# Eight small networks in a row on eight cores: first loads split and reordered, one mask on another engine, two banks for the last outputs

## The chip, the cores and the metric

One Trainium2 chip, all 8 cores. Each core computes two of the sixteen samples from start to end, with no traffic between cores. The time is device microseconds of the slowest core, the median of the runs. TensorE is PE below, VectorE DVE, ScalarE ACT, GpSimd POOL, SyncE SP.

## The reference

Four layers, each an attention block and a feed-forward block with a residual sum, for x of 128 tokens by 128 channels per sample and a context of 120 keys:

```python
x = x + window_attention(ctx, layernorm(x), lens, places, W_a, W_c)    # L0
x = x + ffn0(layernorm(x))      # 8 experts of 512, two chosen, gelu, bias, then a layer norm
x = x + heads(layernorm(x), ctx, ctx, tau, delta, ...)                 # L1, 16 heads
x = x + ffn1(layernorm(x))      # 16 gated experts of 64 and a shared one
x = x + heads(layernorm(x), ...)                                       # L2
x = x + ffn2(layernorm(x))      # 8 experts of 512, relu, bias
x = x + heads(layernorm(x), ...)                                       # L3
x = x + ffn3(layernorm(x))      # 8 experts of 512, gelu

# window attention: mask = (idx < max(p - 16, 0)) | (idx > min(p + 16, len))
# score = where(mask, -1e9, q W_a k);  align = softmax(score) * exp(-(idx - p)^2 / 128)
# out = tanh(concat(align @ ctx, q) @ W_c.T)
# experts: comb = softmax weights of the two best, zero elsewhere
# out = sum over e of comb[e] * (act(x @ W1[e] + b1[e]) @ W2[e])
```

## The kernel before

Everything is float32, a sample is one tile of 128x128, and a product of 128x128 by 128x128 appears as two matmul instructions in the trace. All 8 experts of a feed-forward layer are computed for both samples; the routing only weighs them. For each expert e of a layer, four products `hidden` fill one of two banks (psH, by e % 2), ACT writes the gelu or relu of that bank into hT[e % 2], four products `out` sum up in the single bank psY, and DVE adds comb[e] times psY to x (`add_expert`, L1172). `out(e)` waits on the count `y_added` until the addition of e - 1 has read psY (L1422 and after).

The order of the work of each engine isn't written out. `steps()` (from L74) lists all steps with a cost, the steps that they follow and a rank, the arrivals of the loads among them as dates; `plan()` (L418) sets them one after the other, each time the step whose start plus 0.03 us times its due number is least. The due numbers stand in the table URGENCY (L261), one for each step. `kept_warm()` (L461) adds products of zeros where PE would be idle early. Each engine then runs its own list, in that order, and waits on semaphores; an engine can't pass a waiting step.

The loads: SP issues x, the weights waT and wcT of the window attention, the lengths, the keys' weights of the first head layer (heads0), the first expert's weights, small, the second expert's, keyrows, two biases, and then the other experts as the table MOE0_FROM cuts them (L69): experts 2 and 3 as one load of 1 MB, 4 and 5, 6 and 7. `hidden` of the first expert of a load waits for that load (L1403). After these come the other heads, gated_w and moeB (layer 2), and moeA again (layer 3) once layer 0 has used it. ACT issues two loads: contexts with the identity matrix (ctx_in), and iota with the places (places_in).

The start, for each sample g: DVE makes mean and variance of x, POOL the inverse root, DVE subtracts the mean, PE transposes (`window_front`), multiplies (`window_scores`), DVE scales the scores and adds the mask (`window_shift`, L1061), ACT the exponential, DVE `window_align`, PE and ACT `window_align` and `window_mix`, ACT the tanh, DVE adds to x. The mask (`window_mask`, L1042 to L1047) is three operations of DVE for each sample on `window_tables`, which needs places and lengths. ACT's Gelu table is loaded by `gelu_table` (L919) after both samples' exponentials. After that, layer 0's experts run for sample 0, and then for sample 1.

The places in attention that the prediction speaks of: `maxima` (L1110) are two reductions m_pad on DVE for each of the six turns of attention; `gates`, `silu`, `up` and `weigh` are the gated layer's steps.

## Time and profile before

| | us |
|---|---|
| median of the runs | 173.23 (173.21 to 173.46) |
| profiled execution, its own time | 173.8 |
| its span, slowest core (core 2) | 172.0 |
| spans of the other cores | 170.0 to 171.5 |
| PE busy on core 2 | 160.5 (93%) |
| ACT, DVE, POOL busy on core 2 | 91.9, 85.1, 41.7 |

The page is that of the slowest core of one execution. A span runs from a core's first to its last instruction; 1.8 us of the profiled time lie around it. Matmuls overlap in PE's pipeline, so a busy share of 93% says that PE has no long gaps, and not that it runs at its peak. The granted TensorE clock was at its full level (2.4 GHz) on all cores, 0.996 to 1.000 of it on average.

### The profile page before, as it was taken

To read this page: it belongs to the slowest core of one execution; us is meant where nothing else is said; L and a number is where in the kernel's file an instruction comes from. 1 tells how busy PE (TensorE), PEld (TensorE's weight loads), DVE (VectorE), ACT (ScalarE), POOL (GpSimd) and SP (SyncE) were. 2 spreads that over 40 slices of the span, in tenths; PEclk is the share of its full clock that TensorE was granted. 3 is DMA by queue.
4 is the path that set the end of the run, shared out by engine and by line. 5 is a ranking of instruction groups with operands and counts; after the bars stand their busy time and mean duration, and the time that the engine had idled before them with its cause. 6 is when DMAs were issued, how large, how long until landed. Compare 5 with 4: busy or idle time off the path is not lost.

```text
span 172.0 us, 4870 instructions; the slowest of 8 cores (170.0 to 172.0 us)
## 1 busy us (share of the span) xinstructions
PE 160.5 (93%) x1852; PEld 149.3 (87%) x1852; DVE 85.1 (49%) x272; ACT 91.9 (53%) x245; POOL 41.7 (24%) x124
## 2 busy tenths in 40 slices
PE   7988699999999788989999999999999999999993
PEld 7867599999989767778889999999988899999992
DVE  2983122547336986578765626334543462442111
ACT  2666576564898351324756454665656427724240
POOL 8224733540004730214066000330001500022000
PEclk9999999999999999999999999999999999999999
DMA  5899999799910998000000000000000000000000
GB/s 138 213 263 341 323 307 366 264 322 312 328 72 0 358 293 330 6 4 0 4 0 0 4 4 0 0 2 4 4 0 6 0 0 4 0 4 15 0 4 15
DMA packets 3942, 18.52 MB, mean 108 GB/s; under 512 B 704, under 2 KB 2128, under 8 KB 3152
## 3 DMA queue, kind: packets, MB, share of 16 engines
q1 hardware_dynamic: 3632, 17.97, 32.1%
q8 instruction: 15, 0.25, 0.6%
q10 hardware_dynamic: 288, 0.25, 0.5%
q14 instruction: 7, 0.06, 0.1%
HBM read 18.09 MB, written 0.13 MB: 106 GB/s over the span
## 4 chain that ended last, share of the span: by engine, by line
PE 70%; DVE 8%; DMA 6%; issue 5%; SPq 5%; ACT 4%; POOL 1%; ACTq 0%; DVEq 0%; POOLq 0%
PE psY L1230 27%; PE psH L1230 24%; PE psS L1230 16%; DMA moeA<-in_moe 6%; SPq L678 3%; PE psM L1230 1%; DVE m_pad L1110 1%; ACT hT L965 1%; DVE gated_h L1203 1%; DVE gated_h L1195 1%; ACT probs L914 1%; ACT L965 1%; PE psH L1462 1%; SPq L700 1%; ACT L914 1%
## 5 line engine op out<-in xcount | busy, mean ns | idle before, releaser
L965 ACT ACTIVATE hT<-psH,small 128x128 f32<-128x128 f32 x128 | 36.4, 370 | 26.0 <-PE psH L1230 20.1
L1230 PE MATMUL psY<-moeA,hT 128*128 128x128 f32 x256 | 36.0, 280 | 1.2 <-ACT hT L965 0.6
L1230 PE MATMUL psH<-xnT,moeA 128*128 128x128 f32 x256 | 34.2, 277 | 1.9 <-DMA moeA<-in_moe 1.5
L1230 PEld LDWEIGHTS psY<-moeA,hT 128*128 128x128 f32 x256 | 31.4, 191 | 3.0 <-ACT hT L965 1.1
L1230 PEld LDWEIGHTS psH<-xnT,moeA 128*128 128x128 f32 x256 | 31.3, 192 | 2.3 <-DMA moeA<-in_moe 1.8
L1172 DVE SCALAR_TENSOR_TENSOR x<-psY,comb,x 128x128 f32<-128x128 f32 x32 | 11.2, 349 | 26.8 <-PE psY L1230 24.2
L763 POOL TENSOR_TENSOR rstd_experts<-mv_experts,half 128x1 f32<-128x1 f32 x8 | 4.5, 558 | 65.2 <-DVE mv_experts L1014 65.2
L961 ACT ACTIVATE hT<-psH 128x512 f32<-128x512 f32 x16 | 9.6, 597 | 16.8 <-PE psH L1230 14.9
L1230 PE MATMUL psY<-moeB,hT 128*128 128x128 f32 x128 | 18.2, 280 | 0.0
L1230 PE MATMUL psH<-xnT,moeB 128*128 128x128 f32 x128 | 17.5, 277 | 0.0
L1230 PEld LDWEIGHTS psY<-moeB,hT 128*128 128x128 f32 x128 | 15.9, 191 | 0.6 <-ACT hT L965 0.2
L1230 PEld LDWEIGHTS psH<-xnT,moeB 128*128 128x128 f32 x128 | 15.8, 192 | 0.3 <-issue 0.2
L1110 DVE TENSOR_REDUCE m_pad<-psS 128x8 f32<-128x960 f32 x12 | 13.4, 1151 | 4.2 <-PE psS L1230 4.2
L914 ACT ACTIVATE probs<-psS 120x1024 f32<-120x1024 f32 x12 | 11.7, 1020 | 5.2 <-PE psS L1230 5.1
L1172 DVE SCALAR_TENSOR_TENSOR acc<-psY,comb,acc 128x128 f32<-128x128 f32 x14 | 4.9, 348 | 16.3 <-PE psY L1230 15.9
L1230 PE MATMUL psH<-xnT,gated_w 128*128 128x128 f32 x80 | 10.6, 282 | 1.7 <-DVE gated_h L1203 1.4
L1230 PEld LDWEIGHTS psH<-xnT,gated_w 128*128 128x128 f32 x80 | 9.5, 191 | 2.5 <-DVE gated_h L1203 1.9
L1230 PE MATMUL psH<-still 128*128 128x128 f32 x44 | 8.2, 341 | 1.0 <-DVE still L995 1.0
L1119 DVE RECIPROCAL rden<-psS 128x128 f32<-128x128 f32 x6 | 5.7, 956 | 6.3 <-PE psS L1230 6.3
L740 POOL TENSOR_TENSOR keys_of<-keys_of,keyrows 128x240 f32<-128x240 f32 x12 | 8.1, 695 | 2.9 <-ACT keys_of L905 2.9
L1230 PEld LDWEIGHTS psH<-still 128*128 128x128 f32 x44 | 7.4, 251 | 1.2 <-DVE still L995 1.0
L1230 PE MATMUL psS<-q_shift,keys_of 21*120 21x128 f32 x192 | 6.9, 280 | 0.3 <-DVE q_shift L1115 0.3
(172 smaller groups left out, 229.0 us busy)
## 6 DMA issues: line engine op xcount, KB each, us to landing
moeB<-in_moe SPq DMA_DIRECT2D x1, 4096.0 KB, 17.9
moeA<-in_moe SPq DMA_DIRECT2D x1, 4096.0 KB, 17.0
moeA<-in_moe SPq DMA_DIRECT2D x3, 1024.0 KB, 12.2
gated_w<-in_gated SPq DMA_DIRECT2D x1, 1920.0 KB, 19.9
heads<-in_heads SPq DMA_DIRECT2D x3, 516.0 KB, 13.9
moeA<-in_moe SPq DMA_DIRECT2D x2, 512.0 KB, 10.6
heads<-in_heads SPq DMA_DIRECT2D x3, 256.0 KB, 15.4
first<-in_first SPq DMA_DIRECT2D x1, 192.0 KB, 4.0
```

The source lines that it names most:

```text
L678: queue.dma_start(buf[:, lo:hi], t[name][:, lo:hi]).then_inc(s[done], 16)
L700: sp.dma_start(b2_0[0:E8, :], t["b2_0"]).then_inc(s["b2_in"], 16)
L740: pool.tensor_tensor(keys_of[w][:, cols], keys_of[w][:, cols], keyrows[:, 0:GK], ALU.add).then_inc(s["k_done"], 1)
L763: pool.tensor_tensor(rstd[kind][:, cols], mv[kind][:, cols, 1], half[:, cols], ALU.pow).then_inc(s[f"{kind}_rstd"], 1)
L914: act.activation(probs[:, n * 8 * P:(n + 1) * 8 * P], psS[0:KEYS, 2 * n:2 * n + 2, :].rearrange("p j c -> p (j c)"), ACT.Exp, scale=SCALE) ...
L961: act.activation(dst[:, :], bank, ACT.Gelu).then_inc(s["h_ready"], 1)
L965: last = act.activation(dst[:, cols], bank[:, cols], ACT.Relu if i == 2 else ACT.Gelu, bias=b1)
L1110: dve.reduce_max(m_rows, psS[:, rows_of, 0:NJ * KEYS].rearrange("p r (j k) -> p r j k", k=KEYS), AX_X).then_inc(s["max_ready"], 1)
L1119: dve.reciprocal(rden[:, :], ps_den).then_inc(s["rden_ready"], 1)
L1172: dve.scalar_tensor_tensor(acc_of(i, g), ps_y, comb[g][:, e:e + 1], xa[g][:, :] if i == 0 and e == 0 else acc_of(i, g), ALU.mult, ALU.add) ...
L1195: dve.scalar_tensor_tensor(gated_h[:, cols], silu[:, (n % 2) * 2 * P:(n % 2 + 1) * 2 * P], 1.0, psH[:, c % 2, 0:2 * P], ALU.add, ALU.mult) ...
L1230: return pe.matmul(o, l, r, start=start, stop=stop)
```

## The change

x is loaded as two loads, one for each sample, both on SP (the second in the place of the lengths), each with its own semaphore. ACT issues places first, then the lengths, which were on SP, then contexts with the identity. Experts 2 and 3 of layer 0 come as two loads of half a megabyte. The second sample's mask is made on POOL, with four operations and one more buffer, and DVE's second shift waits for it. In the last turn (layer 3, second sample) odd experts' outputs go to bank psS in the place of psY, and `out(e)` waits for the addition of e - 2; expert 1 waits for the attention's last use of that bank. The dates and dependencies in `steps()` follow, and nearly all due numbers of URGENCY are new: of 591 entries before and 588 after, 577 differ. All orders may therefore differ.

```diff
-MOE0_FROM = (0, 1, 2, 4, 6, E8)
+MOE0_FROM = (0, 1, 2, 3, 4, 6, E8)
...
-    for name, at in (("start", 0.9), ("x", 3.75), ("ctx", 4.5), ("wa", 4.9), ("places", 4.8), ("wc", 6.0), ("lens", 4.8), ("heads0", 9.3), ("moe0_0", 11.0), ("small", 11.8), ("moe0_1", 13.2),
-                     ("keyrows", 14.0), ("b2", 14.2), ("moe0_2", 16.8), ("moe0_3", 19.8), ("moe0_4", 23.0), ("wq0", 25.2), ("heads1", 26.7), ("heads2", 28.7), ("gated", 36.3),
+    for name, at in (("start", 0.9), ("x0", 3.4), ("x1", 5.0), ("ctx", 4.7), ("wa", 4.9), ("places", 3.9), ("wc", 6.0), ("lens", 4.0), ("heads0", 9.3), ("moe0_0", 11.0), ("small", 11.8), ("moe0_1", 13.2),
+                     ("keyrows", 14.0), ("b2", 14.2), ("moe0_2", 15.5), ("moe0_3", 17.6), ("moe0_4", 20.2), ("moe0_5", 23.4), ("wq0", 25.2), ("heads1", 26.7), ("heads2", 28.7), ("gated", 36.3),
...
-        mask = add("vector", "window_mask", g, cost=0.93, after=[tables], rank=r)
+        mask = add("pool" if g else "vector", "window_mask", g, cost=1.5 if g else 0.93, after=[tables], rank=r)
...
-                out[e] = add("tensor", "out", *a, e, k, cost=0.223, rank=4, after=[gelu[e], first_acc.get(e - 1), chain["y"] if e == 0 else None])
+                out[e] = add("tensor", "out", *a, e, k, cost=0.223, rank=4, after=[gelu[e], first_acc.get(e - 2 if i == 3 and g == G - 1 and e > 1 else e - 1) if e != 1 or i < 3 or g < G - 1 else None, chain["y"] if e == 0 else None])
...
 URGENCY = {
...
-    ('scalar', 'gelu', 3, 1, 5): 8, ('scalar', 'gelu', 3, 1, 6): 25, ('scalar', 'gelu', 3, 1, 7): 6, ('scalar', 'gelu_table'): 7,
...
-    ('scalar', 'window_keys', 1): 3, ('scalar', 'window_tanh', 0): 9, ('scalar', 'window_tanh', 1): 0, ('scalar', 'window_values'): 6,
...
+    ('scalar', 'gelu', 3, 1, 7): 2, ('scalar', 'gelu_table'): 6, ('scalar', 'heads_front', 0, 0): 1, ('scalar', 'heads_front', 0, 1): 27,
...
+    ('scalar', 'window_keys', 1): 21, ('scalar', 'window_tanh', 0): 25, ('scalar', 'window_tanh', 1): 25, ('scalar', 'window_values'): 3,
...
+        def ps_out(i, g, e):
+            return psS[:, 0, 0:P] if last_turn(i, g) and e % 2 else ps_y
...
+        def last_turn(i, g):
+            return i == 3 and g == G - 1
...
-            sp.dma_start(x[:, :], t["x"]).then_inc(s["x_in"], 16)
+            sp.dma_start(tok(x, 0), tok(t["x"], 0)).then_inc(s["x_in0"], 16)
             load(sp, first, "first", FIRST["waT"].start, FIRST["wcT"].stop, "wa_in")
-            sp.dma_start(lens_i[:, :], t["lens"]).then_inc(s["lens_in"], 16)
+            sp.dma_start(tok(x, 1), tok(t["x"], 1)).then_inc(s["x_in1"], 16)
...
+            def window_mask(g):
+                cols, pos = slice(g * KEYS, (g + 1) * KEYS), first[:, FIRST["iota"]]
+                pool.wait_ge(s["places_in"], 16)
+                pool.wait_ge(s["tables_ready"], 1)
+                pool.tensor_scalar(outside[:, cols], pos, w_lo[:, g:g + 1], None, ALU.is_lt)
+                pool.tensor_scalar(outside_hi[:, :], pos, w_hi[:, g:g + 1], None, ALU.is_gt).then_inc(s["mask_step"], 1)
+                pool.wait_ge(s["mask_step"], 1)
+                pool.tensor_tensor(outside[:, cols], outside[:, cols], outside_hi[:, :], ALU.add).then_inc(s["mask_step"], 1)
+                pool.wait_ge(s["mask_step"], 2)
+                pool.tensor_scalar(outside[:, cols], outside[:, cols], 0.0, MASKED, ALU.is_gt, ALU.mult).then_inc(s["mask_ready"], 1)
...
+            load(act, first, "first", FIRST["iota"].start, FIRST_N, "places_in")
+            act.dma_start(lens_i[:, :], t["lens"]).then_inc(s["lens_in"], 16)
             load(act, first, "first", FIRST["ctxT"].start, FIRST["ident"].stop, "ctx_in")
-            load(act, first, "first", FIRST["iota"].start, FIRST_N, "places_in")
...
+                if g:
+                    dve.wait_ge(s["mask_ready"], 1)
...
-                    if n:
-                        pe.wait_ge(s["y_added"], n)
+                    if last_turn(i, g) and e == 1:
+                        pe.wait_ge(s["project_done"], HEAD_LAYERS * G)
+                    elif n:
+                        pe.wait_ge(s["y_added"], n - 1 if last_turn(i, g) and e else n)
...
-                last = mm(ps_y, hT[e % 2][:, k * P:(k + 1) * P], w2_chunk(i, e, k), start=k == 0, stop=k == HC - 1)
+                last = mm(ps_out(i, g, e), hT[e % 2][:, k * P:(k + 1) * P], w2_chunk(i, e, k), start=k == 0, stop=k == HC - 1)
```

## Rows read from the trace of the kernel before

**Rows 1.** Page: span, busy us (share) xinstructions of PE, chain's shares by line.

```profile
span 172.0 us, 4870 instructions; the slowest of 8 cores (170.0 to 172.0 us)
...
PE 160.5 (93%) x1852; PEld 149.3 (87%) x1852; DVE 85.1 (49%) x272; ACT 91.9 (53%) x245; POOL 41.7 (24%) x124
...
PE psY L1230 27%; PE psH L1230 24%; PE psS L1230 16%; DMA moeA<-in_moe 6%; SPq L678 3%; PE psM L1230 1%; DVE m_pad L1110 1%; ACT hT L965 1%; DVE gated_h L1203 1%; DVE gated_h L1195 1%; ACT probs L914 1%; ACT L965 1%; PE psH L1462 1%; SPq L700 1%; ACT L914 1%
```

**Rows 2.** The view of all cores: span and granted clock of each.

```profile
core 5: 171.2 us, clock 1.000
core 6: 171.5 us, clock 1.000
```

**Rows 3.** PE's timeline, core 2: start, us, engine, line, operation, tiles, count [idle before].

```profile
14.00 2.03 PE L1230 MATMUL psH<-xnT,moeA 128*128 128x128 f32 x16
...
19.16 0.71 PE L1230 MATMUL psH<-xnT,moeA 128*128 128x128 f32 x4 [1.53 <-DMA moeA<-in_moe]
...
22.17 0.83 PE L1230 MATMUL psH<-xnT,moeA 128*128 128x128 f32 x6
```

**Rows 4.** PE timeline of core 6, from h0 to h4.

```profile
14.31 2.03 PE L1230 MATMUL psH<-xnT,moeA 128*128 128x128 f32 x16
...
21.66 0.94 PE L1230 MATMUL psH<-xnT,moeA 128*128 128x128 f32 x6 [0.64 <-DMA moeA<-in_moe]
```

**Rows 5.** PE timeline of core 4, from h0 to h4.

```profile
13.62 2.03 PE L1230 MATMUL psH<-xnT,moeA 128*128 128x128 f32 x16
...
20.20 0.94 PE L1230 MATMUL psH<-xnT,moeA 128*128 128x128 f32 x6
```

**Rows 6.** PE timeline of core 5, from h0 to h4.

```profile
14.44 2.03 PE L1230 MATMUL psH<-xnT,moeA 128*128 128x128 f32 x16
...
21.28 0.94 PE L1230 MATMUL psH<-xnT,moeA 128*128 128x128 f32 x6
```

**Rows 7.** Timeline of core 2 at the end: last gelu, last product.

```profile
167.01 0.60 ACT L961 ACTIVATE hT<-psH 128x512 f32<-128x512 f32 x1 [1.25 <-PE psH L1230]
...
168.46 1.13 PE L1230 MATMUL psY<-moeA,hT 128*128 128x128 f32 x8 [0.59 <-DVE x L1172]
```

**Rows 8.** Timelines at the end, core 6 and then core 4: last product.

```profile
167.97 1.13 PE L1230 MATMUL psY<-moeA,hT 128*128 128x128 f32 x8 [0.59 <-DVE x L1172]
...
166.51 1.13 PE L1230 MATMUL psY<-moeA,hT 128*128 128x128 f32 x8 [0.59 <-DVE x L1172]
```

**Rows 9.** Timeline of core 2, start: ACT's two loads, first sample's chain.

```profile
0.72 0.90 ACTq L678 DMA_DIRECT2D first<-in_first  x2
...
5.29 0.30 PE L1250 MATMUL psH<-first,gated_h 128*128 128x128 f32 x1
...
6.22 0.48 PE L1230 MATMUL psM<-gated_h 128*128 128x120 f32 x2
...
7.05 0.34 DVE L1061 SCALAR_TENSOR_TENSOR gated_h<-psM,rstd_window,outside 128x120 f32<-128x120 f32 x1
```

**Rows 10.** Timeline of core 5 at the start: the first work on x.

```profile
4.71 0.29 DVE L1011 BATCH_NORM_STATS2 stats_window<-x 128x6 f32<-128x128 f32 x1 [2.83 <-DMA x<-in_x]
```

**Rows 11.** Groups by line and shape, POOL: busy us, mean ns | idle before.

```profile
L775 POOL TENSOR_TENSOR x<-x,heads 128x128 f32<-128x128 f32 x6 | 2.7, 454 | 2.9 <-DVE xq L1020 2.9
```

**Rows 12.** Timeline of core 2: ACT's table load, and the second sample's x.

```profile
11.13 1.28 ACT L919 ACT_TABLE_LOAD   x1
...
14.93 0.29 DVE L1073 TENSOR_TENSOR x<-x,gated_h 128x128 f32<-128x128 f32 x1
```

**Rows 13.** Windows, core 2: us, PE PEld DVE ACT POOL, clock, DMA share, GB/s.

```profile
9.00:14.00 5.00, 4.20 (x27) 3.49 (x28) 3.49 (x16) 3.29 (x9) 0.93 (x2) 1.00 0.99 288
14.00:20.00 6.00, 4.13 (x34) 3.71 (x34) 2.12 (x10) 3.63 (x12) 4.24 (x18) 1.00 0.99 323
```

**Rows 14.** DMA issues by line, core 2: tile, queue, count, KB, us to landing.

```profile
first<-in_first ACTq DMA_DIRECT2D x1, 61.0 KB, 4.2
```

**Rows 15.** The page's costliest groups: the reductions of the attention's maxima.

```profile
L1110 DVE TENSOR_REDUCE m_pad<-psS 128x8 f32<-128x960 f32 x12 | 13.4, 1151 | 4.2 <-PE psS L1230 4.2
```

More of the change, by code:

```diff
@@ L96, in steps @@
         r = 0 if g == 0 else 5
-        stats = add("vector", "window_stats", g, cost=0.45, after=[arrive["x"]], rank=r)
+        stats = add("vector", "window_stats", g, cost=0.45, after=[arrive[f"x{g}"]], rank=r)
         root = add("pool", "window_root", g, cost=0.55, after=[stats])
@@ L274 @@
-    ('pool', 'weights', 1, 1): 22, ('pool', 'weights', 2, 0): 4, ('pool', 'weights', 2, 1): 26, ('pool', 'weights', 3, 0): 22,
-    ('pool', 'weights', 3, 1): 20, ('pool', 'window_root', 0): 9, ('pool', 'window_root', 1): 2, ('pool', 'zero_values'): 10,
-    ('scalar', 'comb', 0, 0): 28, ('scalar', 'comb', 0, 1): 27, ('scalar', 'comb', 2, 0): 12, ('scalar', 'comb', 2, 1): 10,
-    ('scalar', 'exp', 0, 0, 0): 4, ('scalar', 'exp', 0, 0, 1): 11, ('scalar', 'exp', 0, 1, 0): 12, ('scalar', 'exp', 0, 1, 1): 27,
@@ new lines @@
+    ('tensor', 'out', 3, 0, 3): 2, ('tensor', 'out', 3, 0, 4): 13, ('tensor', 'out', 3, 0, 5): 22, ('tensor', 'out', 3, 0, 6): 14,
+    ('tensor', 'out', 3, 0, 7): 21, ('tensor', 'out', 3, 1, 0): 16, ('tensor', 'out', 3, 1, 1): 19, ('tensor', 'out', 3, 1, 2): 17,
+    ('tensor', 'out', 3, 1, 3): 26, ('tensor', 'out', 3, 1, 4): 9, ('tensor', 'out', 3, 1, 5): 21, ('tensor', 'out', 3, 1, 6): 17,
+    ('tensor', 'out', 3, 1, 7): 15, ('tensor', 'output', 0, 0, 0): 27, ('tensor', 'output', 0, 0, 1): 3, ('tensor', 'output', 0, 1, 0): 24,
@@ new lines @@
+    ('tensor', 'queries', 1, 0): 17, ('tensor', 'queries', 1, 1): 2, ('tensor', 'queries', 2, 0): 9, ('tensor', 'queries', 2, 1): 10,
+    ('tensor', 'scores', 0, 0): 7, ('tensor', 'scores', 0, 1): 6, ('tensor', 'scores', 1, 0): 16, ('tensor', 'scores', 1, 1): 19,
+    ('tensor', 'scores', 2, 0): 18, ('tensor', 'scores', 2, 1): 7, ('tensor', 'shift', 0, 0): 11, ('tensor', 'shift', 0, 1): 4,
+    ('tensor', 'shift', 1, 0): 14, ('tensor', 'shift', 1, 1): 23, ('tensor', 'shift', 2, 0): 3, ('tensor', 'shift', 2, 1): 4,
@@ L410 @@
+    ('vector', 'window_mask', 0): 11, ('vector', 'window_shift', 0): 5, ('vector', 'window_shift', 1): 18, ('vector', 'window_stats', 0): 24,
+    ('vector', 'window_stats', 1): 25, ('vector', 'window_tables'): 13,
 }
@@ L538, in build @@
         outside = sb("outside", [P, GK])
+        outside_hi = sb("outside_hi", [P, KEYS])
         gauss = sb("gauss", [P, GK])
@@ L1171, in add_expert @@
                 dve.wait_ge(s["comb_ready"], turn_f(i, g) + 1)
-                dve.scalar_tensor_tensor(acc_of(i, g), ps_y, comb[g][:, e:e + 1], xa[g][:, :] if i == 0 and e == 0 else acc_of(i, g),
+                dve.scalar_tensor_tensor(acc_of(i, g), ps_out(i, g, e), comb[g][:, e:e + 1], xa[g][:, :] if i == 0 and e == 0 else acc_of(i, g),
                                          ALU.mult, ALU.add).then_inc(s["y_added"], 1)
```

291 lines of the change are left out of this document (143 added, 148 removed).

## The prediction

> **What bounds the kernel now.** I read the page first: TensorE (PE) is busy for 160.5 of 172.0 us, and its lines carry most of the chain that ended last; the only transfer in that chain is the load of the first experts' weights, moeA, with 6% [rows 1]. So anything off PE's path is worth nothing, and the question is where PE waits. Then the view of all cores: the spans run from 170.0 to 172.0 us [rows 1, 2], for one program with one order, and the time is that of the slowest core.
>
> The timelines say where those 2 us arise. Call h0 the first expert's first product of feed-forward layer 0, h4 that of expert 4, out7 the last product of the kernel. From h4 to out7 core 4 takes 166.51 - 20.20 = 146.31 us, core 6 167.97 - 21.66 = 146.31, core 2 168.46 - 22.17 = 146.29 [rows 3 to 5, 7, 8]. Whatever differs between cores has happened by h4. And from h0 to h4 core 4, which shows no wait for weights there, takes 20.20 - 13.62 = 6.58 us [rows 5]; against that, core 2 takes 8.17 (1.59 more: PE waits 1.53 at 19.16 for moeA, the load of experts 2 and 3), core 6 takes 7.35 (0.77 more: it waits 0.64 at h4 for the load of experts 4 and 5), core 5 takes 6.84 (0.26 more) [rows 3, 4, 6]. So each core's end is its h0, plus 6.58, plus its wait for weights, plus a constant. At the kernel's end there is one more wait on all cores: the last product starts 0.59 us late, because DVE must first take the one before it out of the shared bank psY [rows 7, 8].
>
> **The profiled execution and the runs.** Its time is 173.8 for a span of 172.0, so 1.8 lies around it; the median of the runs is 173.23. Core 2's wait is the longest there; core 6's 171.5 + 1.8 = 173.3 is where the median lies. I take it that a usual run is set by a core like 5 or 6, and that 1.53 us on core 2 was more than usual.
>
> **The change part by part.**
>
> *Last odd outputs in another bank.* In the last turn out(e) no longer waits for the addition of e-1. Only out7 waits today, since in the other steps a hidden product stands between. After the edit out7 waits for its gelu (167.01 + 0.60 = 167.61 us on core 2) and for PE's own queue; with up to 0.18 for the handover it starts at 167.6 to 167.8 where it now starts at 168.46 [rows 7]: 0.7 us gained, 0.59 (the wait itself) to 0.85 as bounds. Next is the addition of expert 7, which still has to follow that of 6, and 6's is over before out7 ends. The row is the same on all cores [rows 8], so this term doesn't depend on who is slowest. The borrowed bank is psS, which the attention leaves free before the last layer: no new wait.
>
> *Experts two and three (of 0 to 7) as two loads of half a megabyte.* h2 then waits for half as many bytes. In the stretch where these loads land the core moves 323 GB/s [rows 13], so 0.52 MB are 1.6 us: core 2's wait of 1.53 at h2 goes. What is late next: expert 3 at the old date of the pair, and h4, whose load is as large as before and lies behind the same bytes. On core 6 h4 can't start before 21.66, split or not. But with h2 earlier PE can do an output product (0.9 us) before h4 instead of after it, and the wait becomes work. Whether it does is the order's choice. The plan's own dates put experts 4 and 5 at 20.2 us and expert 2 at 15.5, which leaves room for three outputs by then, where before expert 2 was dated 16.8. I therefore count the waits at h2 and h4 as filled: 1.59 on core 2, 0.77 on core 6, 0.26 on core 5. One more issue on SP is hidden behind a queue that is full. Bounds of this part on the core that sets the time: all of it, or nothing, or a loss of 0.4: the stretch in which the half-megabyte loads land shows 288 GB/s against 323, both at a DMA share of 0.99 [rows 13], and 1.05 MB at 288 take 0.39 us longer.
> The Trainium skill, "DMA: Bandwidth & Descriptors", section Bandwidth, speaks against this edit: it asks for transfers of at least 1 MiB and fits a fixed 2.0 us to each. By that, an estimate from the page, the second half would cost 2.0 more and the forecast would be some 173.9. The rows speak against paying it in full: 0.99 of the DMA engines' time is taken at either size, so the fixed part of one load lies under the bytes of another.
>
> *x by sample; places and lengths ahead of contexts.* The first sample's chain is x, statistics, transpose (5.29), scores (6.22), shift with mask (7.05), and so on to h0 at 14.00 [rows 3, 9]. Half of x saves about 0.25 us where x is late (core 5, whose DVE starts at 4.71 [rows 10]). The transpose also needs the contexts' load, which holds the identity: it moves from first to third on ACT's queue. Today the second of that queue, issued at about 1.2, lands 4.2 us later, so at 5.4 [rows 9, 14], and the transpose starts at 5.29: with the third in that place it is some 0.1 to 0.4 late. On the other side the first mask is made before the scores come: DVE starts the shift at 7.05, while the scores ended at 6.22 + 0.48 = 6.70 [rows 9], so at most 0.35 is gained. Bounds -0.5 to +0.4, and I take -0.1, nearest to core 5's x, since that core has the latest h0.
>
> *Second mask on Pool.* Four steps there; an addition of 128x128 takes Pool 454 ns [rows 11], so about 1.8 us in Pool's queue, after the two roots and before the key pairs. The second sample's x is added at 14.93 on core 2 [rows 12], after h0, and PE has eight experts of the first sample to do before it needs the second's. So that chain is hidden behind h0 to h7; what the edit takes from DVE lay in gaps. Zero, and if Pool were 2 us late, zero as well, apart from rival 2.
>
> *The due times.* Almost every entry of URGENCY differs (577), so the order beyond some 22 us can't be read off by hand. I count nothing and carry a bound: the chain holds reductions m_pad of 1.15 us each [rows 1, 15], and one more or one fewer of them on the chain is 1.15 either way.
>
> **Sum.** Core 5: 171.2 - 0.26 - 0.7 - 0.1 = 170.1. Core 6: 171.5 - 0.77 - 0.7 = 170.0. Core 2: 172.0 - 1.59 - 0.7 = 169.7. The slowest is 170.1, and with 1.8 around it the profiled time would be 171.9, 1.9 under its own 173.8. The runs' median loses less, 173.23 - 171.9 = 1.3, as core 2's long wait was hardly in it. **Forecast 171.9 us**, own range 171.3 to 172.5.
>
> **The rivals.**
> 1. *The wait only moves to h4.* The order keeps h4 ahead of the outputs, or the half loads land later. Then core 6 keeps its 0.77: 171.5 - 0.7 + 1.8 = 172.6, and with 0.39 later weights 173.0; core 2, whose next load isn't seen to land before 22.17 [rows 3], would keep its span but for the end: 172.0 - 0.7 + 1.8 = 173.1. For it: h4's load isn't touched, and cores 5 and 6 wait there today. Against: PE would have a ready product in hand.
> 2. *No change: the Gelu table load of ACT slips ahead of the first sample's tanh.* It takes 1.28 us [rows 12] and follows the second sample's exp, which now comes earlier. h0 is late by 1.28 on every core: core 5 comes to 170.1 + 1.28 + 1.8 = 173.2. For it: the due time of that tanh went from 9 to 25, the table's from 7 to 6. Against: the plan prices that load.
> 3. *Slower: the new order lets PE wait on DVE in the first attention and the gated layer.* Two reductions m_pad per attention turn compete on DVE with the gated products. Each that comes ahead of a product PE has nothing else to do for costs 1.15. One more eats the gain (173.1), from the second on the kernel is slower: 171.9 + 2.3 = 174.2. For it: DVE is on the chain there already. Against: the old order has the same freedom.
> 4. *Better than forecast: one such reduction fewer on the chain*, 170.8.
>
> **How the numbers follow.** A measurement of this kernel tells about 0.2% from no change, 0.35 us, so "same" is 172.9 to 173.6. Chances: forecast 0.50; rival 1 (172.6 to 173.1) 0.18, of which 0.04 falls into "same"; rival 2 0.08, same; rival 3 0.14, slower; rival 4 0.10. Faster 0.50 + 0.14 + 0.10 = 0.74, same 0.04 + 0.08 = 0.12, slower 0.14. The range from 170.7 to 173.4 takes in all but rival 3 and edges of the others. The likeliest sign holds most, so no second range is needed.
>
> **What would show it.** In the profile after: out7 starts under 0.2 us after its gelu (right), or still after an addition (wrong). The wait at h2 for moeA is gone on all cores; a wait at h4 of over 0.3 with an output product behind it is rival 1. The spans of the cores lie closer than 2.0 us. A later table load in front of the tanh is rival 2. If the stretch from h4 to out7 isn't about 0.7 shorter plus the output products moved ahead of h4, the due times did it, and m_pad on the chain tells which way. The prediction is wrong if the slowest core's loss sits outside these places.

## The result and the profile after

The changed kernel takes 174.45 us (median of 12 runs, 173.98 to 175.88) beside 173.36 for the kernel before on the same chip: ratio 1.0069, 95% interval 1.0049 to 1.0090. It is slower by 0.7%, where 0.8% faster was forecast. The profiled execution took 174.23 us. Medians and ratios, here and below, leave out single executions (193 to 197 us) in which some cores show a mean granted clock near 0.82.

The page of the kernel after, on its slowest core, which is core 0: span, busy times, chain by line.

```profile
span 172.3 us, 4871 instructions; the slowest of 8 cores (170.3 to 172.3 us)
...
PE 161.6 (94%) x1848; PEld 149.7 (87%) x1848; DVE 85.5 (50%) x269; ACT 89.7 (52%) x243; POOL 44.0 (26%) x128
...
PE psH L1253 25%; PE psY L1253 21%; PE psS L1253 16%; DMA first<-in_first 3%; ACT hT L985 2%; PE psM L1253 2%; ACT probs L934 2%; POOL rstd_experts L771 1%; DVE m_pad L1133 1%; ACT keys_of L925 1%; DVE xa L1040 1%; DVE gated_h L1226 1%; PE psM L1408 1%; DVE gated_h L1218 1%; ACT L943 1%
```

Beside [rows 1] one thing has changed places: moeA, the load of the first experts' weights, had 6% of the chain and is gone; the load of contexts and identity (`first<-in_first`) has come in with 3%. The view of all cores, after:

```profile
core 0: 172.3 us, clock 0.990
...
core 2: 172.2 us, clock 1.000
core 3: 170.4 us, clock 1.000
```

The spread is as wide as before [rows 1, 2], and it now arises ahead of h0. PE's timeline of core 0 (first transpose, first scores, zero products, transpose of the second sample, h0), then the same places of core 3, with h4 at its end:

```profile
6.86 0.33 PE L1273 MATMUL psH<-first,gated_h 128*128 128x128 f32 x1 [1.99 <-DMA first<-in_first]
...
7.78 0.79 PE L1253 MATMUL psM<-gated_h 128*128 128x120 f32 x2
...
9.65 1.49 PE L1253 MATMUL psH<-still 128*128 128x128 f32 x6
10.93 0.39 PE L1273 MATMUL psY<-first,gated_h 128*128 128x128 f32 x1
...
15.87 2.03 PE L1253 MATMUL psH<-xnT,moeA 128*128 128x128 f32 x16
```

```profile
6.11 0.33 PE L1273 MATMUL psH<-first,gated_h 128*128 128x128 f32 x1 [0.91 <-DMA first<-in_first]
...
7.02 0.48 PE L1253 MATMUL psM<-gated_h 128*128 128x120 f32 x2
...
8.01 0.83 PE L1253 MATMUL psH<-still 128*128 128x128 f32 x6
9.10 0.30 PE L1273 MATMUL psY<-first,gated_h 128*128 128x128 f32 x1 [0.26 <-DVE gated_h L1061]
...
13.99 2.03 PE L1253 MATMUL psH<-xnT,moeA 128*128 128x128 f32 x16
...
21.25 1.06 PE L1253 MATMUL psH<-xnT,moeA 128*128 128x128 f32 x8
```

Two things are to be seen. First, the transpose waits for contexts: it starts at 5.61 to 6.86 us on the eight cores, where it started at 4.89 to 5.73 before (core 2: 5.29 [rows 9]). Second, on core 0 the same products take nearly twice as long as on core 3 behind it (scores 0.79 against 0.48 us, six zero products 1.49 against 0.83), so that h0 comes 15.87 - 6.86 = 9.01 us behind the transpose, against 7.88 on core 3. Four cores (3, 4, 5, 7) took 7.88 or 7.89, the other four 8.75 to 9.41; in the kernel before it was 8.43 to 9.07. h0 lies at 13.60 to 15.87; before it lay at 13.42 to 14.44. No core waits for weights at h2 or h4 any more, which is why moeA left the chain. On four cores h0 is past 15, and the weights have landed by then. On the other four (h0 at 13.60 to 14.50) h4 comes 7.26 to 7.28 behind h0 instead of 6.58 [rows 5], with three output products ahead of it instead of two.

From h0 on, core 3 takes 154.00 us to the end of the last product. Before, core 4, which shows no wait for weights, took 166.51 + 1.13 - 13.62 = 154.02 [rows 5, 8]. So behind h0 nothing was won either, although the end itself does what was predicted. The timeline of core 3 at the end, last gelu and last product:

```profile
166.18 0.60 ACT L981 ACTIVATE hT<-psH 128x512 f32<-128x512 f32 x1 [0.30 <-PE psH L1253]
...
166.93 1.06 PE L1253 MATMUL psS<-moeA,hT 128*128 128x128 f32 x8
```

The last product starts 0.15 us after its gelu, in the other bank, and the wait of 0.59 of [rows 7, 8] is gone. Somewhere between h0 and the end as much was lost as was gained there.

### The profile page after: what moved, and what is told of

The parts are those of the page before. It is cut to its first block, busy times and chain, and to the rows that moved or that the text cites. A ratio compares the mean times of both kernels' runs of the same rounds, so it can differ in the third digit from the quotient of the medians.

```text
span 172.3 us, 4871 instructions; the slowest of 8 cores (170.3 to 172.3 us)
## 1 busy us (share of the span) xinstructions
PE 161.6 (94%) x1848; PEld 149.7 (87%) x1848; DVE 85.5 (50%) x269; ACT 89.7 (52%) x243; POOL 44.0 (26%) x128
## 4 chain that ended last, share of the span: by engine, by line
PE 66%; issue 12%; DVE 8%; ACT 7%; DMA 3%; POOL 3%; ACTq 1%; DVEq 0%; POOLq 0%
PE psH L1253 25%; PE psY L1253 21%; PE psS L1253 16%; DMA first<-in_first 3%; ACT hT L985 2%; PE psM L1253 2%; ACT probs L934 2%; POOL rstd_experts L771 1%; DVE m_pad L1133 1%; ACT keys_of L925 1%; DVE xa L1040 1%; DVE gated_h L1226 1%; PE psM L1408 1%; DVE gated_h L1218 1%; ACT L943 1%
## 5 line engine op out<-in xcount | busy, mean ns | idle before, releaser
L1253 PE MATMUL psY<-moeA,hT 128*128 128x128 f32 x224 | 31.0, 280 | 0.6 <-ACT hT L985 0.3
L1253 PEld LDWEIGHTS psY<-moeA,hT 128*128 128x128 f32 x224 | 27.3, 191 | 2.0 <-ACT hT L985 0.8
L1195 DVE SCALAR_TENSOR_TENSOR x<-psY,comb,x 128x128 f32<-128x128 f32 x28 | 9.7, 347 | 26.4 <-PE psY L1253 24.3
```

The lines of the kernel that those rows point to most:

```text
L1195: dve.scalar_tensor_tensor(acc_of(i, g), ps_out(i, g, e), comb[g][:, e:e + 1], xa[g][:, :] if i == 0 and e == 0 else acc_of(i, g), ALU.mul ...
L1253: return pe.matmul(o, l, r, start=start, stop=stop)
```

## The experiments

The differences given below are against the median of the kernel before on the chip of the same set of runs (173.51, 173.47, 173.73 and 173.34 us, in the order of the sets). A mean span is that of all eight cores over the runs of a kernel; before it is 171.0 us, the slowest core's 171.5 to 171.9. The ratios aren't the quotients of the medians and differ from them by up to 0.17%, some 0.3 us. Theory A was that the contexts landing last make the loss; theory B, that the newly planned order makes it.

| run | what it is | us | ratio, 95% interval |
|---|---|---|---|
| e4 | before + the bank | 172.64 | 0.9955 [0.9934, 0.9976] |
| e5 | before + the two loads of experts 2, 3 | 173.38 | 0.9990 [0.9967, 1.0013] |
| e7 | before + both | 172.96 | 0.9949 [0.9929, 0.9969] |
| e16 | before + the mask on Pool | 173.52 | 1.0008 [0.9988, 1.0029] |
| e14 | before + x in halves | 174.23 | 1.0041 [1.0022, 1.0061] |
| e15 | before + places ahead of contexts | 174.12 | 1.0051 [1.0022, 1.0079] |
| e10 | before + all new loads of the start | 175.08 | 1.0076 [1.0048, 1.0103] |
| e1 | after, contexts first | 176.07 | 1.0160 [1.0119, 1.0201] |
| e2 | after, lengths last | 174.87 | 1.0104 [1.0068, 1.0140] |
| e3 | after, more zero products | 174.87 | 1.0082 [1.0051, 1.0113] |
| e9 | after, loads of before | 174.36 | 1.0059 [1.0039, 1.0079] |
| e8 | after, contexts second on SP | 173.63 | 1.0016 [0.9992, 1.0040] |
| e11 | e8 with nine zero products | 173.81 | 1.0006 [0.9991, 1.0022] |
| e12 | after, order of before from h0 on | 174.01 | 1.0018 [0.9993, 1.0043] |
| e13 | e12 + e8 + nine zero products | 173.10 | 0.9980 [0.9957, 1.0003] |
| e17 | e12 + e8 + three zero products | 172.75 | 0.9952 [0.9928, 0.9975] |

**e1, contexts first again.**

```diff
+load(act, first, ctxT..ident, "ctx_in")
 load(act, first, iota..FIRST_N, "places_in")
 act.dma_start(lens_i, lens)
-load(act, first, ctxT..ident, "ctx_in")
```

> The kernel after, but ACT issues contexts first, then places, then lengths; order of all engines as after. Theory A (late contexts): PE's first transpose starts at 4.8 to 5.4 us on every core where it now starts at 5.6 to 6.9, no core's first products run at half pace, from that transpose to the first expert's first product (h0) it takes about 7.9 us, so h0 is at 12.9 to 13.7 (now 13.6 to 15.9), and the rest is unchanged at 156.4: slowest span about 170.2, time 171.9 to 172.4, ratio to the kernel before 0.992 to 0.995. Theory B (the new due times are what costs): h0 moves, but the slowest span stays over 171.8 and the time at 174. Theory C (it is the split of x or Pool's mask): the first transpose is early, yet h0 stays at 14.5 or later on some cores.

It came to 176.07, 1.6 us worse than the change. The transpose is indeed at 4.98 to 5.04 on all cores, but what follows is later, with h0 at 14.41 to 16.87. That is the picture named for theory C, and yet neither the split of x nor Pool's mask makes it. The timeline of core 1: transpose, ACT's first step on places, scores, and DVE's tables:

```profile
5.01 0.27 PE L1273 MATMUL psH<-first,gated_h 128*128 128x128 f32 x1
...
5.10 0.39 ACT L884 ACTIVATE gauss<-first 128x120 f32<-128x120 f32 x1 [1.69 <-DMA first<-in_first]
...
6.82 0.48 PE L1253 MATMUL psM<-gated_h 128*128 128x120 f32 x2 [1.10 <-ACT gated_h L879]
...
7.88 0.17 DVE L1050 TENSOR_SCALAR w_lo<-first 128x2 f32<-128x2 f32 x1 [3.70 <-DMA lens_i<-in_lens]
```

The changed order has ACT compute both samples' Gaussians from places ahead of the copies that the scores need, and DVE the tables ahead of the second sample. With contexts first, places hold ACT until 5.10 and so the scores by 1.10, and the lengths hold DVE until 7.88. So the order was planned for these loads, and whichever of the three comes last on ACT's queue holds the start. Theory A as "contexts alone" fell.

**e2, lengths last; e3, more zero products.**

```diff
 load(act, ..., "places_in")
-act.dma_start(lens_i, lens)
 load(act, ..., "ctx_in")
+act.dma_start(lens_i, lens)
```

> The kernel after, but ACT issues places, contexts, lengths: only the lengths move behind the contexts. If the lengths' 128 packets of 8 bytes hold up the queue, the first transpose starts at 5.3 or before on all cores and the time is that of the kernel with contexts first, 172 to 172.6. If being behind the places is what delays the contexts, it starts at 5.5 to 6.5 on some cores, some run at half pace, and the time stays at 173.3 to 174.5.

The transpose starts at 5.27 to 6.41, the tables at 5.78 to 6.91 instead of 4.18 to 5.40; what the one gains the other loses, and 174.87 is no better than 174.45.

```diff
-out, at, free_from, turn = [], 0.9, 0.9, -1
+out, at, free_from, turn = [("warm", -1)] * 6, 0.9, 0.9, -1
```

> The kernel after with six more products of zeros (12 instructions) ahead of PE's first transpose, loads as after. Theory A2 (half of the loss is PE's pace, which is low on cores where PE had nothing to do just before): PE is busy until about 6.6, the first transpose starts at 6.6 to 6.9 on all cores, no product after it runs at half pace, from it to h0 7.9 us on all cores, h0 14.5 to 14.8, slowest span about 171.2, time 172.8 to 173.4. Rival (the pace has nothing to do with PE's idle time): some cores still take 8.8 to 9.4 from the first transpose to h0, slowest span 172.5 or more, time 174.3 to 175.

Here h0 comes 7.82 to 7.89 us behind the transpose on all eight cores, and over all runs a granted clock under 0.995 is listed for 1 core of 56, against 29 of 96 with the change as it is and 2 of 144 for the kernel before. So the half pace is tied to PE standing idle ahead of it. The transpose, now behind the added products and the same load, starts at 6.13 to 7.10, and still h0 is at 13.95 to 14.99, its latest core 0.88 earlier than that of the change. The time didn't fall all the same. In the profiled execution a pause of PE on core 4 took the gain (last section); in the other six, without traces, the slowest cores were at 172.5 to 173.9, and what held them stays open.

**e4, the bank alone; e5, the two loads alone; e7, both.**

```diff
-if n: pe.wait_ge(y_added, n)
+if last_turn(i, g) and e == 1: pe.wait_ge(project_done, HEAD_LAYERS * G)
+elif n: pe.wait_ge(y_added, n - 1 if last_turn(i, g) and e else n)
```

> The kernel before with the other bank for the odd outputs of the last turn alone, its order unchanged. My step: the last product starts 0.6 to 0.8 us earlier on all cores, and from h4 to it 145.5 to 145.7 in the place of 146.3; ratio 0.9955 to 0.9965. Rival (psS is slow to come free, or the addition in its place is what ends last): no change, 0.999 to 1.001.

0.87 us less. One window of core 0 of e4 from h0 to the end of the last product (length, then busy us and instructions of PE, PEld, DVE, ACT and POOL, clock, DMA share, GB/s):

```profile
14.28:167.35 153.07, 148.21 (x1783) 138.67 (x1782) 75.87 (x219) 84.45 (x224) 36.27 (x108) 1.00 0.29 100
```

It is 0.95 shorter than the 154.02 of before. Of this 0.76 lies at the last product, which starts 0.09 behind its gelu instead of 0.85 (the wait of 0.59 and a handover); the rest lies in steps of some 0.1 at outputs ahead of it, which no longer wait either.

```diff
-MOE0_FROM = (0, 1, 2, 4, 6, E8)
+MOE0_FROM = (0, 1, 2, 3, 4, 6, E8)
+PLANNED = (0, 1, 2, 4, 6, E8)      # the plan's dates as before
```

> The kernel before with experts 2 and 3 as two loads of 512 KB, and nothing else: the engines' order, the loads of the start and the end stay as they were. If the split does what the prediction took it to do, no product of the first experts layer waits for weights any more (before: 1.53 us on core 2, 0.64 on core 6), the mean span of the eight cores falls by 0.2 to 0.5 us, the slowest by 0.3 to 0.9, and the time comes to 172.6 to 173.2 us beside 173.4 before. If the wait only moves to expert 4 or comes back as another wait, the time stays within 0.2 us of 173.4.

No difference that can be told. PE's waits of core 0 and core 7 in e5, at expert 4:

```profile
22.19 0.94 PE L1231 MATMUL psH<-xnT,moeA 128*128 128x128 f32 x6 [0.76 <-DMA moeA<-in_moe]
...
21.54 0.94 PE L1231 MATMUL psH<-xnT,moeA 128*128 128x128 f32 x6 [0.45 <-DMA moeA<-in_moe]
```

No core waits at h2, but three (0.21 to 0.76 us) wait at h4. The wait moved, as far as one execution shows it. A fixed cost for the second half isn't seen.

> The kernel before with the bank at the end and experts 2 and 3 as two loads, nothing of the start and nothing of the order. The bank alone came to 172.64 us, ratio 0.9955; the split alone to no difference, its wait having moved from expert 2 to expert 4. If the two add up as they came, 172.5 to 172.8 us. If the prediction's term for the split (0.3 to 0.9 us on the slowest core) is there and was only hidden by chance in the run of the split alone, 171.8 to 172.3.

e7 is e4's and e5's edits together: 172.96, 0.77 less than before, like the bank alone. One core (core 6, h0 at 13.95) shows a wait at h4, longer than any in e5:

```profile
22.09 0.94 PE L1237 MATMUL psH<-xnT,moeA 128*128 128x128 f32 x6 [1.43 <-DMA moeA<-in_moe]
```

**e8, contexts second on SP; e9, the loads of before under the changed order; e10, the new loads alone.**

```diff
 sp: x of sample 0
+sp: contexts, identity
 sp: waT, wcT
 sp: x of sample 1
 act: places, lengths
-act: contexts, identity
```

> The changed kernel with the contexts' load taken from ScalarE's queue, where it is third, to SyncE's, where it is second, between the first half of x and the window weights; ScalarE's queue keeps places and lengths, and every engine's order stays. Theory A (the loss is the contexts landing last): the first transpose no longer waits past 5.4 us (after: 5.61 to 6.86), the first hidden product starts at 13.0 to 13.9 us instead of 13.6 to 15.9, and the time falls to 171.4 to 172.8 us, below the kernel before. Theory B (the loss is the planned order of the changed kernel, 0.6 to 0.8 us after the first hidden product and whatever it adds ahead of it): the transpose comes early, but the time stays at 173.4 or more. A third way: the window weights, now third on SyncE's queue, become the last load; then the first scores start 1.5 us or more behind the first transpose, and the time is about 173.

0.82 us better than the change. The issues of ACT's and SP's loads of `first` on core 0 after, and on core 4 of e8 (KB, us to landing):

```profile
first<-in_first ACTq DMA_DIRECT2D x1, 184.0 KB, 5.2
...
lens_i<-in_lens ACTq DMA_DIRECT2D x1, 1.0 KB, 4.0
```

```profile
first<-in_first SPq DMA_DIRECT2D x1, 192.0 KB, 4.3
first<-in_first SPq DMA_DIRECT2D x1, 184.0 KB, 3.7
```

Contexts take 2.4 to 3.8 us there on the eight cores, instead of 3.9 to 5.2 after, besides an issue 0.47 earlier; the transpose is at 4.78 to 5.04 on all cores. But the third way came too: the window weights (192 KB), now third, take 4.2 to 4.9 instead of 2.7 to 4.0 and hold the next product, and behind that wait three cores (2, 3, 6) came to h0 at 15.2 to 15.4, the others at 13.75 to 14.06. PE's timeline of core 3 (late) in e8, the products with these weights and then the scores:

```profile
6.04 1.18 PE L1253 MATMUL psS<-first 128*128 128x120 f32 x4 [0.58 <-DMA first<-in_first]
7.16 0.78 PE L1253 MATMUL psM<-gated_h 128*128 128x120 f32 x2
```

The same four products took 0.68 on core 4.

```diff
 sp: x (whole), waT and wcT, lengths      # as before
 act: contexts, places                    # as before
```

> The changed kernel with only the loads of the start put back as they were before (ScalarE's queue: contexts, places; SyncE's: x whole, window weights, lengths); the changed order, the two loads of experts 2 and 3, the mask on Pool and the bank at the end stay. Theory A: the transpose is back at 4.9 to 5.7 us, the first hidden product at 13.4 to 14.5, less the spread of the cores; the time is 172.4 to 173.4 us. Theory B (the changed order alone costs): 174.2 or more, like the changed kernel. What the run with contexts, places, lengths on one queue showed speaks for a mixture: this order has ScalarE compute from places ahead of the copies that the scores need, so places landing late hold the scores; then 173.4 to 174.2.

174.36: no better than the change, so putting the loads back does not mend it. Core 4 of e9, ACT's Gaussian and the scores:

```profile
6.13 0.40 ACT L883 ACTIVATE gauss<-first 128x120 f32<-128x120 f32 x1 [3.20 <-DMA first<-in_first]
...
7.86 0.48 PE L1252 MATMUL psM<-gated_h 128*128 128x120 f32 x2 [1.09 <-ACT gated_h L878]
```

It is e1's reading again: this order needs places first. The mixture named ahead of the run came out, a little above its range.

```diff
-sp: x (whole), waT and wcT, lengths;  act: contexts, places
+sp: x of sample 0, waT and wcT, x of sample 1;  act: places, lengths, contexts
```

> The kernel before with only the loads of the start changed (x in two halves, places, lengths and contexts in this order on ScalarE's queue); its order, its loads of the experts, its masks and its end stay. Theory A (the loads alone make the loss): the transpose moves from 4.9 to 5.7 to 5.6 to 6.9 us, the first hidden product from 13.4 to 14.4 to some 14.3 to 15.9, with TensorE's matmuls at half their pace between 6 and 11 us on some cores; the time is 174.4 to 175.4 us, 0.6% to 1.2% above before. Theory B (the order makes the loss): within 0.3 us of 173.4.

1.61 us slower than before, in the kernel before's own order. So the loads by themselves make a loss larger than the whole. Core 1 of e10: DVE's statistics of the second sample, then PE's transpose (h0 follows at 17.01):

```profile
6.69 0.29 DVE L1012 BATCH_NORM_STATS2 stats_window<-x 128x6 f32<-128x128 f32 x1 [2.16 <-DMA x<-in_x]
...
7.33 0.33 PE L1251 MATMUL psH<-first,gated_h 128*128 128x128 f32 x1 [2.08 <-DMA first<-in_first]
```

Two loads are late, the contexts and the second half of x, and DVE in this order takes the latter ahead of the tables.

**e14 and e15, the two apart; e16, the mask.**

```diff
-sp: x (whole), waT and wcT, lengths
+sp: x of sample 0, waT and wcT, x of sample 1, lengths
```

> The kernel before with x in two loads on SyncE's queue: the first half, the window weights, the second half, the lengths; contexts and places on ScalarE's queue and every order as before. If the second half of x is a large part of the loss of 1.7 us (VectorE computes its statistics ahead of the tables, and so ahead of the mask and the first shift), the tables move from 5.2 to 6.7 us to 6.3 to 7.5, the first hidden product to 14.5 to 15.5, and the time to 174.0 to 174.8. If the loss is the contexts' place on the other queue, the time stays within 0.4 us of 173.5.

0.89 slower. Core 1, DVE: the second half of x, and then the tables behind it:

```profile
6.30 0.29 DVE L1012 BATCH_NORM_STATS2 stats_window<-x 128x6 f32<-128x128 f32 x1 [1.77 <-DMA x<-in_x]
...
7.42 0.17 DVE L1031 TENSOR_SCALAR w_lo<-first 128x2 f32<-128x2 f32 x1 [0.25 <-DMA lens_i<-in_lens]
```

```diff
-act: contexts, places
+act: places, contexts
```

> The kernel before with the two loads on ScalarE's queue swapped: places, then contexts; nothing else. The contexts' later issue by 0.45 us and their later landing put the first transpose at 5.3 to 6.4 us, as in the run of the changed kernel with the lengths last (before: 4.9 to 5.7). If the contexts carry the loss, the first hidden product moves by 0.4 to 0.8 us and the time to 173.9 to 174.3, with lower granted clocks in some cores. If the tables, which wait for the lengths until 5.2 to 6.7 us anyhow, are what ends last ahead of the first shift, the swap is hidden: 173.3 to 173.7.

0.78 slower, one swap. Core 0: the transpose, DVE's tables and its first shift; then the shift of core 5:

```profile
6.43 0.33 PE L1250 MATMUL psH<-first,gated_h 128*128 128x128 f32 x1 [1.18 <-DMA first<-in_first]
...
6.66 0.17 DVE L1030 TENSOR_SCALAR w_lo<-first 128x2 f32<-128x2 f32 x1 [1.95 <-DMA lens_i<-in_lens]
...
7.92 0.34 DVE L1061 SCALAR_TENSOR_TENSOR gated_h<-psM,rstd_window,outside 128x120 f32<-128x120 f32 x1
...
8.25 0.34 DVE L1061 SCALAR_TENSOR_TENSOR gated_h<-psM,rstd_window,outside 128x120 f32<-128x120 f32 x1 [0.70 <-PE psM L1230]
```

The transpose is at 5.58 to 6.57 on the eight cores, h0 at 14.50 to 16.08. On cores 3, 5, 6 and 7 the shift waits 0.43 to 0.71 for the scores, so there the contexts are what came last. On cores 0, 1, 2 and 4 it follows the mask without a wait: the swap made the lengths late too, though SP issues them as before (tables at 5.82 to 7.30, in the kernel before at 5.19 to 6.28). The two losses, 0.89 + 0.78 = 1.67, agree with the 1.61 of e10, each with an interval of 0.3 to 0.6 to either side; so no cost of the lengths' move to ACT's queue is seen beside them.

```diff
-dve: window_mask 1
+pool: window_root 1, window_mask 1
```

> The kernel before with the second mask on Pool, behind the second root on Pool's list, and nothing else. The prediction costed this at nothing: the second shift on VectorE is not due before 9 us, and the mask takes about 2 us on Pool behind the tables, so it is ready by 8 to 9 us. Then 173.3 to 173.7. If VectorE is a link of the chain behind the first shift, taking the 0.9 us of the mask from it brings the second group forward: 172.9 to 173.3. If Pool's mask comes late for the second shift, 173.7 to 174.2.

0.18 above, within the interval. On core 3 Pool's last step of the mask ends at 8.71 us, and DVE's second shift, which needs it, starts at 9.11:

```profile
8.08 0.63 POOL L781 TENSOR_SCALAR outside<-outside 128x120 f32<-128x120 f32 x1
...
9.11 0.34 DVE L1079 SCALAR_TENSOR_TENSOR gated_h<-psS,rstd_window,outside 128x120 f32<-128x120 f32 x1
```

**e12, the order of before from h0 on.**

```diff
 order ahead of h0: as changed
-order from h0 on: as planned with the new dates and due numbers
+order from h0 on: that of the kernel before
```

> The changed kernel with one thing put back: from the first hidden product on, each engine's order is that of the kernel before; ahead of it everything (loads, order, mask on Pool) is as changed. Read from the traces so far, the changed order runs 0.9 to 1.0 us longer from the first hidden product to the last product (154.03 us, against 153.07 in the kernel before with the bank alone). If that is a second cost of the change beside the late contexts, the mean span falls from 171.6 to 170.6 to 170.8 us and the time from 174.4 to 173.3 to 173.7 us, level with the kernel before. If the late start is the whole loss, the time stays at 174.2 or more.

174.01; the mean span falls from 171.61 to 170.83. The windows from h0 to the end of the last product, core 3 of the kernel after and then core 2 of e12:

```profile
13.99:167.99 154.00, 149.39 (x1787) 138.76 (x1786) 76.54 (x219) 81.83 (x223) 36.10 (x108) 1.00 0.29 100
```

```profile
13.93:167.19 153.26, 148.60 (x1783) 138.82 (x1782) 76.11 (x219) 84.64 (x225) 36.31 (x108) 1.00 0.29 101
```

The changed order is 0.74 longer than that of e12, and 0.93 longer than e4's 153.07. PE is busier in it by 0.79 than in e12, and four matmuls more stand there, all on zeros (12 instead of 8, 2.0 instead of 1.3 us by the groups of lines). So this cost is there, but on three cores of e12 a wait at h4 (0.23 to 0.80) takes most of its gain back, and the median fell by less than the mean span.

**e11, e13 and e17, a better version.**

```diff
+order["tensor"]: 6 zero products ahead of ("window_keys", 0), 3 ahead of ("window_scores", 0)
```

> The kernel with the contexts second on SyncE's queue, and 9 zero products more on TensorE: six between the first transpose and the product of the window weights with the contexts, three ahead of the first scores, where TensorE waits now. There three of the eight cores of the profiled run were at half pace from about 6 to 11 us and had their first hidden product at 15.2 to 15.4 us, the others at 13.8 to 14.1. If what costs them that is TensorE's idle time there, all eight cores come to 13.8 to 14.3 us, no core shows a granted clock under 0.995, and the slowest core's span, and the time, fall by 0.6 to 1.1 us to 172.5 to 173.0. If the late cores have another cause, such as loads landing later on them, the spread of 13.8 to 15.4 stays and the time with it (173.6).

No core of any run shows a granted clock under 0.995 now, but h0 stays at 13.96 to 15.37 and the time at 173.81, as the second case had it. On core 2 the six products took the time themselves, at half pace (2.31, against 1.50 on core 0):

```profile
5.25 2.31 PE L1256 MATMUL psH<-still 128*128 128x128 f32 x12
7.40 0.60 PE L1256 MATMUL psS<-first 128*128 128x120 f32 x4
```

> What the runs so far point to as the better version: the changed order up to the first hidden product and the order of before behind it, the bank at the end, the two loads of experts 2 and 3, the contexts second on SyncE's queue, and the 9 zero products. If the three costs found (late contexts, half pace behind idle time, the changed order behind the first hidden product) are separate and add up, the first hidden product is at 13.8 to 14.3 us on every core, 153.1 us go from it to the last product, and the time is 171.4 to 172.2 us, 0.7% to 1.1% below the kernel before and below the 172.6 of the bank alone. What can take part of it back is a wait for expert 4's weights, up to 0.8 us, as the run with the split alone shows on three cores; then 172.2 to 172.8.

173.10: better than the change by 1.35, but behind the bank alone and above both ranges named ahead: h0 is at 14.42 to 15.45. With three zero products in the place of nine:

> The version with the changed order ahead of the first hidden product and the order of before behind it, the bank, the two loads and the contexts second on SyncE's queue, now with three zero products between the first transpose and the product of the window weights, instead of nine in two places. If the nine took the time themselves (six of them lasted 1.5 us at full pace and 2.3 at half, past the landing of the weights at about 6.1), the first scores come at 6.8 to 7.3 us instead of 7.6 to 8.6 and the first hidden product at 13.7 to 14.2; the time falls to 172.0 to 172.8 us, less what the wait for expert 4's weights takes. If the wait for these weights is by then what sets the end, the time stays at 172.8 to 173.3, and starting earlier is worth nothing.

172.75; h0 is at 13.86 to 14.40 on all cores, closer together than in any other kernel with x in halves. But four cores wait at h4 for 0.59 to 1.08 us, such as core 2:

```profile
13.86 2.03 PE L1258 MATMUL psH<-xnT,moeA 128*128 128x128 f32 x16
...
21.66 0.94 PE L1258 MATMUL psH<-xnT,moeA 128*128 128x128 f32 x6 [1.08 <-DMA moeA<-in_moe]
```

Wherever a core of e5, e7, e13 or e17 waits for expert 4's weights, they let it go at 21.3 to 22.2 us (at 20.9 at the earliest, on one core of e12). With 6.58 us from h0 to h4 [rows 5] a core whose weights land at 21.5 can gain nothing from an h0 before 14.9 (21.5 - 6.58). So e4, e7 and e17 all end at 172.6 to 173.0, though e17 starts ahead of e4 (h0 at 13.99 to 14.88). All three beat both kernels; their intervals overlap, so which is best is not settled.

## Why the prediction was wrong

**The account.** Loads of the start, alone: +1.61 (e10). The bank: -0.87 (e4). The two loads: -0.09 (e5), the mask +0.18 (e16), neither told from nothing. The order from h0 on: +0.81, being the change's +1.09 less the +0.28 of e12. What is left, 0.28 - 1.61 + 0.87 + 0.09 = -0.37, is what the order ahead of h0, made for these loads, seems to give back (the mask's 0.18 left out). The first five come from runs, with intervals of 0.3 to 0.6 us to either side, the last is the remainder and by itself not clear of nothing. The traces bear it out: at full pace the way from the transpose to h0 is 7.88 in the changed order, against 8.43 to 9.07 before.

**The step that failed first: "x by sample; places and lengths ahead of contexts", taken as -0.1 with bounds -0.5 to +0.4.** It weighed the wrong row. The landing time of the second load of ACT's queue (4.2 us for 61 KB) was taken as a date for the third as well, "some 0.1 to 0.4 late"; the third is issued 0.9 us after the first, carries 184 KB, and took 5.2 us on core 0, where the same load in the first place took 3.3. The transpose then waited 0.36 to 1.99 us. The place alone doesn't tell the time: second behind places on ACT's queue (e2) the contexts took 4.1 to 5.2, second behind half of x on SP's (e8), issued at the same 1.2 us, 2.4 to 3.8. In e2 the 192 KB of window weights were issued beside them, in e8 behind them, and what the contexts gained the weights lost. Nor was the second half of x priced: issued behind the window weights it is taken by DVE as late as 6.3 us, and alone it costs 0.89 in an order that has DVE take it early (the changed order takes it at 7.72 to 9.32, and there it holds nothing). Half pace was not in the sum at all; it is worth 0.9 to 1.5 us of a core's way from the transpose to h0 (8.75 to 9.41 against 7.88).
The Trainium skill, "DMA: Bandwidth & Descriptors", section Issuing engines are not separate DMA queues, says that starting DMAs from several engines saves only the time to issue them. The trace agrees: e8 issues the contexts 0.47 us earlier, and beyond that it only moved time from one load to another.

**The due times, counted as nothing with a bound of 1.15.** Inside the bound, with the wrong value: +0.81 behind h0. Rival 3, the slower one, named this place, the time (174.2) and the sign, but not the mechanism: in the after a product does wait 0.51 for m_pad, once, but PE's idle time in the window is no longer than in e12 (154.00 - 149.39 = 4.61 against 4.66), and what grew is its busy time, by 0.79, of which the four zero products are 0.7. So PE has some 0.7 us more without work of the layers there; which step of the new order makes it was not tried. The prediction's own sign for this place came: from h4 to out7 core 3 takes 166.93 - 21.25 = 145.68, only 0.63 less than before, though some 0.7 us of work moved ahead of h4 besides the bank's 0.7.

**The two loads, counted as waits filled (1.59, 0.77, 0.26).** Rival 1 had it right for this part alone: the wait moves to h4 (e5), and the time stays. In the kernel after itself no wait is left, on four cores with h0 past 15, on the others with an output product moved ahead of h4, as the prediction had it: h0 to h4 takes 7.26 us on core 3, against 6.58 before. Whether one of these four would have waited otherwise can't be read. That a second half-megabyte load costs a fixed 2.0 us more was rightly not counted: e5 shows 0.999. In the Trainium skill, "DMA: Bandwidth & Descriptors", the fit with that figure stands in the section Anatomy of one DMA — SWDGE (gpsimd) path and holds for loads that GpSimd issues; here SP issues them.

**The bank, -0.7 with bounds 0.59 to 0.85:** right in place and mechanism; it came out at 0.87 to 0.95, as outputs ahead of the last one had waited a little too. **The mask, 0:** right. **Rival 2:** didn't occur: on core 0 the first tanh is at 12.54 and the table load at 13.47. h0 came late for another reason, on some cores only.

**The model of the whole**, "each core's end is its h0, plus 6.58, plus its wait for weights, plus a constant", held: from h0 to the end of the last product it is 153.1 to 153.6 us (old order from h0 on, with the bank) or 154.0 to 154.3 (without it, or the changed order with it) on every profiled core that shows no wait for weights or pause there. It was used with h0 nearly fixed, and the part of the change that moves h0 got the shortest look.

## What to carry to other kernels

When loads change places, date each one anew: issue time, bytes, and what both queues move ahead of it and beside it, from the row of the load that is most like it, and then ask which engine has that load first in its order, since an order planned for other arrivals waits on the one that is now last (here contexts, then places, then lengths, each in its turn). Time each part of a bundle alone: here one part was worth -0.87 us and two unremarkable changes of loads cost 0.89 and 0.78. And before buying an earlier start, look at what lands next: expert 4's weights at 21.5 us made every start before 14.9 worthless on the cores that got them so late.

## What was not expected of the hardware

PE at half pace without a record of it. The windows of core 0 and then of core 2 of the kernel after (columns as above; the granted clock is third from the end):

```profile
7.00:8.00 1.00, 0.86 (x6) 0.68 (x6) 0.67 (x4) 0.72 (x3) 0.91 (x2) 0.88 1.13 325
8.00:9.00 1.00, 1.00 (x5) 1.00 (x6) 0.37 (x2) 0.00 (x0) 0.18 (x1) 0.50 0.89 223
9.00:10.00 1.00, 1.00 (x7) 1.00 (x6) 0.93 (x5) 0.59 (x3) 0.23 (x1) 0.50 1.02 268
```

```profile
8.00:9.00 1.00, 1.00 (x5) 1.00 (x6) 0.32 (x1) 0.24 (x1) 0.28 (x1) 1.00 1.02 264
9.00:10.00 1.00, 1.00 (x7) 1.00 (x6) 0.90 (x5) 0.51 (x3) 0.15 (x1) 1.00 0.98 278
```

Core 0 had stood idle for 1.99 us and then shows 0.50, which is 1.2 of the 2.4 GHz, and runs as many matmuls in these microseconds as core 2, whose record says 1.00 (idle for 1.36 us before). So matmul durations tell the pace where the record of the clock doesn't. The Trainium skill, "TensorE: Matmul & The Clock Gate", section What's actually happening, has the clock fall to the lower level after idle time; core 0's rows and e3 agree. The idle time just ahead does not tell which cores it hits: core 4 stood idle for 1.37 us and ran its scores at full pace (0.48), core 1 for 0.36 and ran them at half (0.78); the six zero products ahead of that took 1.49 on core 1, against 0.83 for such six at full pace.

PE also stood still once with nothing to wait for. Core 4 of e3, in the midst of 32 products:

```profile
44.73 0.49 PE L1253 MATMUL psS<-keys_of,q 21*128 21x120 f32 x5 [1.52 <-issue]
```

27 of the 32 had run; the other engines then waited for PE, and this core, at 173.4 us, set the time of that execution. Smaller such pauses stand at the same part of the program (0.37 us at 43.10 on core 5 after, 0.65 at 43.78 on core 0 of e8); their cause wasn't tried. Among the profiled cores, 6 of the 56 that ran the changed order from h0 on show such a pause (of 0.15 us or more), and none of the 88 with the order of before; the way from h0 to the end is 0.6 to 2.2 us longer on these six. In e3, with twelve matmuls more at the start, it comes eleven matmuls earlier in the work than on the others, as if it went by the count of instructions. Whether such pauses are a part of the 0.81 is not shown. And a load of 1 KB, the lengths, takes 4.0 us to land on core 0 after, no less than the 192 KB of the window weights (3.8).
